# A two-layer preactivation block on eight cores: the order of work at both images' starts is changed

**Profile.** The page is one execution under the profiler, slowest core; times in us unless marked ns, Lnnn a source line. Parts: engine busy times, 40 slices in busy tenths (PEclk is TensorE's granted clock), DMA queues, the critical chain, the costliest instruction groups (busy, mean ns, idle before and its releaser), DMA issues.

```text
span 665.3 us, 16796 instructions; the slowest of 8 cores (659.4 to 665.3 us)
## 1 busy us (share of the span) xinstructions
PE 590.2 (89%) x7311; PEld 335.1 (50%) x7311; DVE 437.3 (66%) x692; ACT 365.7 (55%) x521; POOL 190.9 (29%) x134
## 2 busy tenths in 40 slices
PE   0469799999999999899868979999999999999993
PEld 0438757484544444344334864747554445444441
DVE  4687664464599999784487874627469999721333
ACT  0598432223268887757456652213319898775553
POOL 1465023232025553203020512332104764400000
PEclk9978999999999999999989989999999999999997
DMA  8900100003655425330733420003165632012333
GB/s 243 327 9 3 67 1 4 1 6 126 183 143 154 132 62 168 128 127 3 251 106 148 121 72 2 4 1 124 55 182 148 167 92 67 12 49 79 127 128 126
DMA packets 28411, 65.58 MB, mean 99 GB/s; under 512 B 5898, under 2 KB 14130, under 8 KB 26930
## 3 DMA queue, kind: packets, MB, share of 16 engines
q1 hardware_dynamic: 27760, 64.35, 31.0%
q10 hardware_dynamic: 578, 0.15, 0.1%
HBM read 35.82 MB, written 17.83 MB: 81 GB/s over the span
## 4 chain that ended last, share of the span: by engine, by line
PE 45%; DVE 35%; ACT 7%; issue 6%; DMA 6%; POOL 2%; SPq 0%; DVEq 0%; ACTq 0%
PE banks L1479 14%; DVE banks L1036 12%; PE banks L1304 9%; PE banks L1337 7%; DVE feat L968 4%; DVE bn_s L820 4%; DVE feat L1064 4%; PE banks L1344 4%; PE banks L1452 3%; DVE pad L997 3%; PE banks L1320 3%; DMA pad<-x 2%; DMA stage<-x 2%; DMA y<-feat 2%; ACT work L692 1%
## 5 line engine op out<-in xcount | busy, mean ns | idle before, releaser
L1479 PE MATMUL banks<-pix,w 128*128 128x512 f16 x768 | 169.5, 380 | 1.5 <-ACT work L661 1.0
L1452 PE MATMUL banks<-pad,diag 64*64 64x512 f16 x648 | 146.9, 380 | 1.8 <-DMA att<-pad 1.1
L1454 PE MATMUL banks<-att,diag 64*64 64x512 f16 x648 | 147.0, 380 | 0.0
L1456 PE MATMUL banks<-att,diag 64*64 64x512 f16 x648 | 147.0, 380 | 0.0
L1458 PE MATMUL banks<-pad,diag 64*64 64x512 f16 x648 | 146.9, 380 | 0.0
L1479 PEld LDWEIGHTS banks<-pix,w 128*128 128x128 f16 x768 | 74.7, 99 | 91.4 <-ACT work L661 2.9
L1452 PEld LDWEIGHTS banks<-pad,diag 64*64 64x64 f16 x648 | 67.1, 107 | 60.7 <-issue 7.5
L560 POOL TENSOR_TENSOR pix<-work,pix 128x1024 f16<-128x1024 f32 x32 | 68.3, 2136 | 89.1 <-ACT pix L669 89.1
L1036 DVE SCALAR_TENSOR_TENSOR banks<-feat,small,banks 128x1024 f32<-128x1024 f32 (+1 forms) x72 | 91.2, 1270 | 1.5
L679 ACT ACTIVATE att<-banks,c,i 128x512 f32<-128x512 f32 x64 | 49.3, 776 | 59.7 <-PE banks L1479 48.0
L1458 PEld LDWEIGHTS banks<-pad,diag 64*64 64x64 f16 x648 | 67.1, 107 | 5.8
(11 more groups left out here) (217 smaller groups left out, 1029.6 us busy)
## 6 DMA issues: line engine op xcount, KB each, us to landing
stage<-x SPq DMA_DIRECT2D x32, 512.0 KB, 4.4
y<-feat SPq DMA_DIRECT2D x64, 256.0 KB, 2.8
att<-pad SPq DMA_DIRECT2D x128, 82.5 KB, 2.3
pad<-x SPq DMA_DIRECT2D x3, 2048.0 KB, 11.8
stage<-x SPq DMA_DIRECT2D x2, 2048.0 KB, 10.7
stage<-x SPq DMA_DIRECT2D x2, 1024.0 KB, 9.3
att<-x SPq DMA_DIRECT2D x1, 2048.0 KB, 22.5
feat<-x SPq DMA_DIRECT2D x1, 2048.0 KB, 21.7
```

Of the source, the lines that this page charges most:

```text
L1452: mm(out[1][0:H], diag[0:H, t % 2, ws, i, 0, :], img16[0:H, xs, r + HR:r + ROWS, dx:dx + WW], start=first, stop=end)
L1454: mm(out[1][H:P], diag[0:H, t % 2, ws, i, 1, :], swap[0:H, k_sw, xs, dy:dy + HR, dx:dx + WW], start=first, stop=end)
L1456: mm(out[0][0:H], diag[H:P, t % 2, ws, i, 1, :], swap[H:P, k_sw, xs, dy:dy + HR, dx:dx + WW], start=first, stop=end)
L1479: ins = mm(pw_ps[n], w16[:, t, ws, u * P:(u + 1) * P], hid[:, j, t, hs, :], start=(t == 0 and ws + hs == 0), stop=(t == T - 1 and ws == 1))
```

**Old kernel.**

| | before |
|---|---|
| time, median of three | 668.32 us |
| profiled execution, its own time | 667.47 us |
| its span on the slowest core (cores: 659.4 to 665.3) | 665.3 us |
| granted TensorE clock, mean of a core, of full speed | 0.967 to 0.977 |
| TensorE busy | 590.2 us (89%) |
| VectorE busy | 437.3 us (66%) |
| ScalarE busy | 365.7 us (55%) |
| GpSimd busy | 190.9 us (29%) |
| first `update` of the first image starts | 86.87 us |
| first `update` of the second image starts | 398.30 us |
| `low_a`, 2,560 columns on VectorE | 2.81 us |
| TensorE busy in 340 to 350, 350 to 360, 380 to 390, 390 to 400 us | 6.07, 7.62, 7.16, 7.46 us |

**Task.**

```python
# x: (16, 512, 64, 64) f32, bases: (1, 512, 64)
def _gn(v, G=32, eps=1e-5):            # group norm, no affine part
    ...

def _L0(feats, bases):                 # expectation-maximisation attention
    f = feats.reshape(B, C, H * W)
    b = _l2norm(bases, axis=1)
    for _ in range(3):
        attention = softmax(einsum('bcn,bck->bnk', f, b), axis=2)      # logits, softmax
        b = einsum('bcn,bnk->bck', f, _l1norm(attention, axis=1))      # update
        b = _l2norm(b, axis=1)
    return einsum('bck,bnk->bcn', b, attention)

def _L1(x, ...):
    h = prune(relu(bn(depthwise3x3(x) + dw_b)), 4.0)
    h = relu(bn(pointwise(h) + pw_b))
    return prune(h, 0.001)

x = x + _L0(_gn(x), bases)
x = x + _L1(_gn(x), ...)
```

**Modification.** Four things are done. First image: the logits of channel tile 0 are computed before the last tile is ready and those of tile 1 among the first turned blocks, the low half of the pointwise weights is made earlier, and the preparation of the depthwise taps moves from ahead of the first softmax to behind the last one of the first stage. Between the images: the order on VectorE changes, statistics, finishes and turned blocks stand in other places, and the low halves of the second image are made whole on VectorE but for half of tile 2. First stage of both images: softmax and evacuations have another order, the last four blocks are turned between the update groups (one of the three banks becomes bank 0), and an update group waits only for the blocks that it reads. Two `keep_warm` calls (8 and 7 matmuls) go away and one has 8 instead of 12.

```diff
-WARM_LOW = 12
-WARM_BASES = 8
-WARM_SOFTMAX = 7
+WARM_LOW = 8
...
-    LOP = 3 * N // 8
-    LOP0 = (3 * N // 4, 3 * N // 4, 3 * N // 4, LOP)
+    POOL_LOW = [(3 * N // 4, 3 * N // 4, 3 * N // 4, 3 * N // 8)] + [(0, 0, N // 2, 0)] * (B - 1)
...
+    LAST_TURN = 0
+    BETWEEN = (5, 3)
...
+    EV_VECTOR = (0, 1, 3, 5, 8, 9, 12, 13, 15, 18, 20, 22, 23, 25, 27, 29, 31)
+    EV_FIRST = (0, 1, 2, 3, 4, 5, 6, 7, 9, 12, 14, 18, 20, 23, 25, 27, 31)
...
-        tr_ps = [banks[:, 4 + i, :].bitcast(F16) for i in range(3)]
+        tr_ps = [banks[:, LAST_TURN if e >= NT - 6 and e % 3 == 2 else 4 + e % 3, :].bitcast(F16) for e in range(NT)]
...
             def lo_a(batch, t):
-                pool.wait_ge(a_hi, nth(a_hi, batch, 2 * t + 2))
-                px = slice(0, LOP0[t] if batch == 0 else LOP)
+                share = POOL_LOW[batch][t]
+                pool.wait_ge(a_hi, nth(a_hi, batch, 2 * t + (1 if share <= N // 2 else 2)))
+                if share == 0:
+                    pool.sem_inc(a_lop, 1)
+                    return
+                px = slice(0, share)
                 pool.tensor_tensor(halves[t][:, 1, px], staged(batch, t)[:, px],
                                    halves[t][:, 0, px], ALU.subtract).then_inc(a_lop, 1)
...
                 if not last:
                     pow_a(b + 1, 0)
-                    for t in range(1, T):
-                        pow_a(b + 1, t)
-                        lo_a(b + 1, t - 1)
-                    lo_a(b + 1, T - 1)
+                    pow_a(b + 1, 1)
+                    lo_a(b + 1, 0)
+                    lo_a(b + 1, 1)
+                    pow_a(b + 1, 2)
+                    lo_a(b + 1, 2)
+                    pow_a(b + 1, 3)
+                    lo_a(b + 1, 3)
...
-                take_block(b, 17)
-                take_block(b, 19)
+                def take_blocks(lo, hi):
+                    for e in range(lo, hi):
+                        if EV_OWNER[b][e] == 'a':
+                            take_block(b, e)
+
+
+                take_blocks(EARLY, EARLY + 6)
                 exponentials(0, 0)
-                take_block(b, 21)
-                take_block(b, 22)
+                take_blocks(EARLY + 6, NT - 6)
                 high(0, 0)
-                take_block(b, 24)
-                take_block(b, 26)
                 exponentials(0, 1)
-                take_block(b, 28)
+                take_blocks(NT - 6, NT - 4)
                 high(0, 1)
-                take_block(b, 30)
                 exponentials(0, 2)
+                exponentials(0, 3)
+                take_blocks(NT - 4, NT - 2)
+                high(0, 2)
+                take_blocks(NT - 2, NT)
 
                 for s in range(STAGES):
-                    for g in range(3 if s == 0 else 0, NG + 1):
+                    for g in range(NG if s == 0 else 0, NG + 1):
...
-                            for e in (2 * j - 4, 2 * j - 3):
+                            for e in (2 * j - 6, 2 * j - 5):
...
-                        for k, at in enumerate(((1, 4), (1, 5), (2, 4), (2, 5), (3, 4), (3, 5))):
+                        for k, at in enumerate(((1, 3), (1, 4), (2, 4), (2, 5), (3, 3), (3, 4))):
                             if not last and (u, j) == at:
                                 hi_a(b + 1, k // 2, k % 2, b)
                 if not last:
-                    for e in range(EARLY - 4, EARLY):
+                    for e in range(EARLY - 6, EARLY - 4):
                         if EV_OWNER[b + 1][e] == 'a':
                             take_block(b + 1, e)
                     for h in range(2):
                         hi_a(b + 1, T - 1, h, b)
+                    for e in range(EARLY - 4, EARLY):
+                        if EV_OWNER[b + 1][e] == 'a':
+                            take_block(b + 1, e)
...
             def low_a(batch, t):
+                share = POOL_LOW[batch][t]
+                if share == 0:
+                    dve.wait_ge(a_hi, nth(a_hi, batch, 2 * t + 1))
+                    dve.tensor_tensor(halves[t][:, 1, 0:N // 2], staged(batch, t)[:, 0:N // 2],
+                                      halves[t][:, 0, 0:N // 2], ALU.subtract)
                 dve.wait_ge(a_hi, nth(a_hi, batch, 2 * t + 2))
-                px = slice(LOP0[t] if batch == 0 else LOP, N)
+                px = slice(share if share > 0 else N // 2, N)
                 dve.tensor_tensor(halves[t][:, 1, px], staged(batch, t)[:, px],
...
+            def tap_parts():
+
+                dve.wait_ge(taps_in, 16)
...
             def body(b, last):
 
+                def take_blocks(lo, hi):
+                    for e in range(lo, hi):
+                        if EV_OWNER[b][e] == 'v':
+                            take_block(b, e)
+
+
                 softmax(b, 0, 0)
+                take_blocks(EARLY + BETWEEN[b], EARLY + 5)
+                softmax(b, 1, 1)
                 normalise(b, 0, 0)
-                take_block(b, 23)
-                take_block(b, 25)
-                softmax(b, 1, 1)
-                take_block(b, 27)
+                take_blocks(EARLY + 5, NT - 6)
                 normalise(b, 1, 1)
-                take_block(b, 29)
-                take_block(b, 31)
                 softmax(b, 2, 2)
+                take_blocks(NT - 6, NT - 4)
+                softmax(b, 3, 3)
+                normalise(b, 2, 2)
+                take_blocks(NT - 4, NT - 2)
+                normalise(b, 3, 3)
+                take_blocks(NT - 2, NT)
+                if b == 0:
+                    tap_parts()
 
                 for s in range(STAGES):
-                    for g in range(3 if s == 0 else 0, NG + 1):
+                    for g in range(NG + 1 if s == 0 else 0, NG + 1):
...
                     stats_a(nb, 0)
                     spread_a(nb, 0)
+                    stats_a(nb, 1)
                     scale_a(nb, 0)
-                    stats_a(nb, 1)
+                    spread_a(nb, 1)
                     finish(b, 0)
-                    spread_a(nb, 1)
                     scale_a(nb, 1)
                     low_a(nb, 0)
                     finish(b, 1)
                     stats_a(nb, 2)
+                    low_a(nb, 1)
                     spread_a(nb, 2)
-                    low_a(nb, 1)
+                    finish(b, 2)
                     scale_a(nb, 2)
-                    finish(b, 2)
                     take_block(nb, 0)
                     take_block(nb, 1)
+                    stats_a(nb, 3)
                     take_block(nb, 3)
-                    stats_a(nb, 3)
                     take_block(nb, 5)
                     spread_a(nb, 3)
+                    low_a(nb, 2)
+                    take_block(nb, 8)
                     scale_a(nb, 3)
-                    take_block(nb, 8)
                     take_block(nb, 9)
-                    low_a(nb, 2)
                     take_block(nb, 12)
+                    low_a(nb, 3)
                     take_block(nb, 13)
                     take_block(nb, 15)
                     finish(b, 3)
-                    low_a(nb, 3)
-                    for e in (16, 18, 20):
-                        take_block(nb, e)
+                    take_block(nb, 18)
...
             variance_a(0, 2)
+            w16_low(0)
             shift_a(0, 2)
+            w16_low(1)
             stats_a(0, 3)
+            w16_low(2)
             spread_a(0, 3)
+            w16_low(3)
+            assert n[0] == SETUP_W, n[0]
             variance_a(0, 3)
             take_block(0, 0)
             shift_a(0, 3)
-            take_block(0, 1)
-            take_block(0, 2)
-            w16_low(0)
-            take_block(0, 3)
-            w16_low(1)
-            take_block(0, 4)
-            w16_low(2)
-            w16_low(3)
-            assert n[0] == SETUP_W, n[0]
+            for e in range(1, EARLY // 2):
+                take_block(0, e)
             low_a(0, 2)
...
-            low_a(0, 3)
-            take_block(0, 12)
-            take_block(0, 14)
-            for e in (16, 18, 20):
-                take_block(0, e)
...
+            take_block(0, 12)
+            low_a(0, 3)
+            take_block(0, 14)
+            take_block(0, 18)
+            take_block(0, 20)
...
                 if e >= 3:
                     own, ev = (evv_ok if EV_OWNER[b][e - 3] == 'v' else eva_ok), EV_NTH[b][e - 3]
                     pe.wait_ge(own, nth(own, b, ev))
+                if e == NT - 6:
+                    pe.wait_ge(sub_ok, nth(sub_ok, b, 1))
                 pe.sem_inc(gate, 1)
                 t, blk = BLOCKS[e]
-                out_v = tr_ps[e % 3].rearrange("p (i s c) -> p i s c", s=2, c=P)
+                out_v = tr_ps[e].rearrange("p (i s c) -> p i s c", s=2, c=P)
...
-                        for e in range(EARLY, EARLY + 5):
+                        for e in range(EARLY, EARLY + BETWEEN[b]):
                             turn_block(b, e)
                         pe.wait_ge(a_lov, nth(a_lov, b, T))
```

(102 more changed lines are left out.)

**Effect.** Change in run time: -2.3%.

The changed kernel takes 651.61 us (median of four runs, 651.05 to 656.65), the kernel before 668.3 us: a ratio of 0.9768 with a 95% interval of 0.9738 to 0.9797, some 15.5 us less. The spans by core are 641.7 to 649.3 us.

What follows compares the result with a forecast made beforehand. TensorE was taken as the bound over most of the span, so only its waits at the two images' starts could be won: about 7 us plus 6 us, together 13; 668.3 - 13 is about 655.5 us, range 650 to 662.

Steps and rivals of the forecast that it cites:

- between the images and the second start, 6 us forecast: Between the images: 3.6 + 3 + 1.6, about 8 us, less 2 expected to stay with VectorE's own chain: 6 us.
- a wait for GpSimd (3.6 us): Between the images: TensorE's 3.6 us wait for GpSimd's low half was expected to vanish.
- half of the waits for evacuated blocks (3 us): Between the images: about half of TensorE's 6.0 us wait for evacuations stuck behind finishes was expected to go.
- the warming matmuls: Between the images: warming matmuls, with the last blocks hidden between the updates, were counted as 1.6 us won.
- The first image, 7 us forecast: First image's start: 2.96 + 1.89 + 2.12 + 1.6 - 1.5, about 7 us won.
- The early logits and the 8 dropped warming matmuls: First image: tile 0's logits move under TensorE's wait for the last statistics, 2.96 us; 8 warming matmuls go, 1.89 us.
- a later scale of the last tile: First image: weights' low halves and two groups of early logits stand ahead of this scale, estimated 1.5 us later.
- the updates' shorter waits without 7 warming matmuls: First image: updates no longer wait for all blocks, and 7 warming matmuls between them go, some 1.6 us.
- the taps: First image: the taps, holding the first softmax from 75.00 to 77.12 us, go behind it, 2.12 us won.
- VectorE's added columns: Between the images: 1,536 more columns in three tiles, some 1.7 us each, 5 us in all, about as much regained.
- The rival: Between the images: whole low halves make VectorE the bound, finish and scale some 5 us later, about 671 us; slower 0.04.

**Why the prediction was right, and where two of its terms were not.**

I forecast 655.5 us (650 to 662; 668.3 less 13 is 655.3) and faster; measured were 651.6 us against 668.3. Direction, range and the size of the sum held, 13 us forecast and some 15.5 to 16.7 measured. The shares did not: I had too much for the first image and too little for the rest, and that the sum came close is in part luck.

- **Main cause.** Of the 16 us, 11.3 went between the two images, from the last depthwise to the last pointwise matmul (108.4 to 97.1 us, medians of eight cores). There the order of work on VectorE and TensorE and the second image's low halves act together. TensorE runs in order and met the small statistics matmuls of the second image before VectorE had their input: 5.6 us of waits in the median core, and 0.5 us after the change. Its idle time in the stretch fell from 13.1 to 6.0 us in all. With VectorE's order alone put back, the changed kernel took 660.6 us and the stretch 105.5. With only the new order in the kernel before, it took 672.6 us and the stretch 105.1; with the new low halves beside it 663.3 us and a stretch of 96.0. That last kernel had the whole gain of the stretch and more, but its second start took 5.6 us longer than before; the changed kernel's other second start takes 8.3 us less than that, and which part of it does so was not taken apart.
- **Why the low halves matter.** Before, GpSimd and VectorE both began their parts of a tile's low half when the second high half was there. GpSimd then took 5.74 us for what took 3.10 us alone, and the load into the tile's buffer waits for it. That load was issued 53.0 us after the last depthwise matmul and is now issued 43.9 us after it (medians of eight cores). The new order alone brought 5.6 us of this (47.4), as it starts the low half sooner; with GpSimd's share kept and only its start moved to the first high half the load came at 44.0, the stretch fell from 105.1 to 99.2 us and the time from 672.6 to 666.3 us (on two chips; 7.2 us less by the ratios to the kernel before). The Trainium skill ("SBUF — State Buffer", section "SBUF: two separate sides") says that VectorE and GpSimd share one pair of ports, which an instruction holds for its whole length while the other engine is blocked, and that a VectorE instruction with two inputs in SBUF takes it against a GpSimd instruction that reads SBUF. The trace agrees: 2.83 us of VectorE's subtraction and 3.10 us of GpSimd's make 5.93, measured were 5.74.
- **The step that was mis-sized most: between the images and the second start, 6 us forecast, 14.0 measured** (11.3 and 2.7). I priced a wait for GpSimd (3.6 us), half of the waits for evacuated blocks (3 us) and the warming matmuls. The wait for GpSimd did go, but waits for evacuated blocks took much of its place: in the median core the waits for GpSimd and for blocks together fell from 6.5 to 4.9 us between the images and stayed at 4.8 us between the pointwise layer and the first update. So these two terms, 6.6 us in my sum, were worth 1.6. I left out the statistics waits (5.6 to 0.5 us), of which the slowest core had 4.3 us in the very window that I had read, and the clock: in the median core TensorE ran 6.8 us of the stretch at the lower granted level (1.2 GHz, not 2.4) before and 3.4 after, which is some 2 us of the time; in the worst core it was 17.1 us before. About 1 us of the 11.3 is turned blocks that now stand behind the last pointwise matmul. The warming matmuls and the blocks turned between the updates belong to the second start, which took 2.7 us less as a whole.
- **The first image, 7 us forecast, 3.3 measured.** The early logits and the 8 dropped warming matmuls were priced at 4.85 us, less 1.5 for a later scale of the last tile; the updates' shorter waits without 7 warming matmuls at 1.6; the taps at 2.12. The first softmax came 3.0 us earlier, and with the taps put back 1.1 us earlier, so logits and warming brought 1.1 us there and not 3.35: the last tile's scale began 2.8 us later in the median core (I had said 1.5), ScalarE stands behind it with the evacuations, and TensorE waited 1.67 us for them in the slowest core. From the first softmax to the end of the updates it took 24.0 us before and 22.0 in the changed kernel with the taps ahead, so the term of 1.6 us came as 2.0. The taps were on the path to the softmax but hardly on that to the end: moved back, they cost 1.9 us at the softmax and 0.3 us at the end of the updates, as that stretch takes 23.8 us with the taps behind.
- **What held.** VectorE's added columns were paid back by passes no longer slowed beside GpSimd: VectorE's busy time went from 437.3 to 433.6 us, the scale from 4.92 to 2.41 us and the last finish from 8.24 to 5.39 us. The softmax of the second image still waited for that finish (18.1 us behind the pointwise layer against 17.6), and the gain of that start came behind it, 11.1 to 7.1 us from softmax to first update.
- **The rival**, that whole low halves would make VectorE the bound and the time 671 us, did not come: with GpSimd's share put back, but started at the first high half, the changed kernel took 655.45 us, 3.8 us more by the medians.

**What to carry to other kernels.**

An engine that runs in order should meet a small matmul only when its input is ready, but moving its place alone may only move the wait: with the one place moved in the kernel before, the time did not change (667.6 us), and with all places and VectorE's order moved but GpSimd's late start kept it rose to 672.6. Look at what a late low half or a late finish holds, above all a load into its buffer, and start the slower engine's part on the first half of the input, so that it does not run beside the faster engine's part: 6.3 us here, on top of the new order; without that order it was not tried. Price a wait of TensorE with the granted clock of the stretch behind it as well as with its own length.

**What was unexpected of the hardware.**

- VectorE's subtraction kept its length (2.83 us) when GpSimd's began 0.05 us after it, and GpSimd's grew from 3.10 to 5.74 us; a scale that VectorE began 0.3 us after GpSimd's subtraction grew from 2.41 to 4.92 us. In both cases the engine that came second paid, and the other did not.
- The same wait of 2.43 us of TensorE left the granted clock at 1.00 over the next 20 us in four cores of one execution, while three other cores show 0.84 and one 0.92. A wait of 3.70 us with one of 1.52 us behind it had 12 matmuls between them that took 4.44 us instead of 2.75.
